# Text basis of a two-modality forward pass: whole turns rounded in floating point on VectorE, subtracted on GpSimd

### What is the reference?

```python
def text_branch(...):
    ...
    amps = amps * ctx[:, :, None]
    lp = locality_shapes[byte_sequence]
    byte_pos = jnp.linspace(0.0, 1.0, S, dtype=jnp.float32)
    center = byte_pos[None, :] + lp[..., 0] * 0.05
    xd = continuous_positions[:, None, :] - center[..., None]
    amp_scale = jax.nn.sigmoid(lp[..., 2])
    phase = lp[..., 3] * jnp.pi
    abs_w = jnp.abs(lp[..., 1])
    TWO_PI = 2.0 * jnp.pi
    basis_total = jnp.zeros((B, S, P), dtype=jnp.float32)
    for s in range(N_SCALES):
        width = abs_w * multiscale_widths[s] + 1e-05
        z = xd / width[..., None]
        basis = jnp.exp(-0.5 * z * z) * jnp.cos(phase[..., None] + TWO_PI * z)
        basis_total = basis_total + basis * (amp_scale[..., None] * scale_weights[s] ** 2)
    semantic_field = jnp.einsum('bsp,bsd->bpd', basis_total, amps)
```

### What was edited?

VectorE converted the turns to whole numbers (int32) in `kb` and subtracted them from the turns in place. Now it adds and then subtracts 1.5 * 2^23 in one floating-point instruction, which leaves the rounded turns in `kb`, and GpSimd subtracts `kb` from the turns. GpSimd does this for unit m + 1 at the head of its loop's turn m, ahead of the turn's other entries: the two small loads at m = 4 and m = 6 and the sums of unit m. VectorE's rounding waits until GpSimd has read `kb` of the unit before.

```diff
--- before.py
+++ after.py
@@ -37,6 +37,7 @@
 CH = S // T
 E, EP = 6, 3
 EPS = 1e-5
+ROUND = 1.5 * 2.0 ** 23
 TWO_PI_IN = 2 * np.pi * (1 - 2.0 ** -21)
 NS = 8
 NW = 8
@@ -158,7 +159,7 @@
         conv2_act = sem("conv2_act"); ctx_mm = sem("ctx_mm"); emb_mm = sem("emb_mm"); emb_out = sem("emb_out")
         tvec = sem("tvec"); tact = sem("tact")
         tail_in = sem("tail_in"); text_in = sem("text_in")
-        pos_in = sem("pos_in"); pos2_in = sem("pos2_in"); xd_ready = sem("xd_ready"); r_done = sem("r_done"); squared = sem("squared")
+        pos_in = sem("pos_in"); pos2_in = sem("pos2_in"); xd_ready = sem("xd_ready"); r_done = sem("r_done"); whole = sem("whole"); squared = sem("squared")
         exp_done = sem("exp_done"); sin_done = sem("sin_done"); product = sem("product"); e_free = sem("e_free")
         summed = sem("summed"); field_mm = sem("field_mm"); field_sb = sem("field_sb"); field_tr = sem("field_tr")
         field_out = sem("field_out"); vch = sem("vch"); dstep = sem("dstep"); pstep = sem("pstep")
@@ -387,7 +388,16 @@
                         pool.wait_ge(pstep, 16 * l + 2 * t + 2)
                         G(basis[:, :], basis[:, :], e[:, 0:S], ALU.add).then_inc(summed, 1)
 
+                def fraction(m):
+
+                    r = rb[:, m % 2, :]
+                    pool.wait_ge(whole, 16 * l + m + 1)
+                    G(r, r, kb[:, :], ALU.subtract).then_inc(r_done, 1)
+
+                fraction(0)
                 for m in range(UNITS):
+                    if m + 1 < UNITS:
+                        fraction(m + 1)
                     if m == 4:
 
                         pool.wait_ge(h_ready, 16 * l + 16)
@@ -495,7 +505,7 @@
             link(V.tensor_tensor(amps[:, :, :], embt[:, :, 0:D], bc(amp, D), ALU.mult))
             V.tensor_copy(tv[:, 9], amp).then_inc(tvec, 1)
 
-            CHAINED = 32
+            CHAINED = 16
 
             def basis_part(l, stage_name, step, chained):
 
@@ -525,8 +535,8 @@
                                               ALU.mult, ALU.add)
                     chain(ins)
                 if "r" in part:
-                    chain(V.tensor_copy(kb[:, :].bitcast(I32), r))
-                    V.tensor_tensor(r, r, kb[:, :].bitcast(I32), ALU.subtract).then_inc(r_done, 1)
+                    dve.wait_ge(r_done, 16 * l + m)
+                    V.tensor_scalar(kb[:, :], r, ROUND, -ROUND, ALU.add, ALU.add).then_inc(whole, 1)
                 if "p" in part and m:
                     e, r = eb[:, (m - 1) % 2, :], rb[:, (m - 1) % 2, :]
                     dve.wait_ge(exp_done, 16 * l + m)
```

### Where does the old version spend its time?

The page is one execution under the profiler, slowest core; times in us unless marked ns, Lnnn a source line. Parts: engine busy times, 40 slices in busy tenths (PEclk is TensorE's granted clock), DMA queues, the critical chain, the costliest instruction groups (busy, mean ns, idle before and its releaser), DMA issues.

```text
span 1272.2 us, 27308 instructions
## 1 busy us (share of the span) xinstructions
PE 1082.5 (85%) x10542; PEld 659.1 (52%) x10542; DVE 766.6 (60%) x1162; ACT 665.2 (52%) x883; POOL 173.5 (14%) x164
## 2 busy tenths in 40 slices
PE   7999979888688978589989597988869996897896
PEld 3455668544458734349744266764423322375275
DVE  2001758658667847686858675775873542453567
ACT  2222256677865677774667775566787213001610
POOL 1000012212102211201212201221232000000022
PEclk9777888899799889698989888789979998765998
DMA  2000746740146860045851035561000000000001
GB/s 73 20 16 1 221 151 238 184 158 1 43 115 238 230 196 1 11 126 183 267 157 78 1 95 176 206 172 40 1 34 1 0 3 2 1 1 1 1 13 26
DMA packets 45097, 110.57 MB, mean 87 GB/s; under 512 B 9929, under 2 KB 9929, under 8 KB 44809
## 3 DMA queue, kind: packets, MB, share of 16 engines
q1 hardware_dynamic: 35296, 90.74, 22.1%
q10 hardware_dynamic: 9216, 16.78, 5.6%
q0 software_dynamic: 448, 1.19, 0.3%
HBM read 73.83 MB, written 1.18 MB: 59 GB/s over the span
## 4 chain that ended last, share of the span: by engine, by line
PE 54%; issue 21%; DVE 11%; ACT 5%; POOL 4%; DMA 4%; DVEq 1%; POOLq 0%; SPq 0%; ACTq 0%
PE bank L1161 8%; PE bank L1146 6%; PE bank L1113 4%; PE bank L1321 3%; PE bank L1049 3%; PE bank L1188 3%; PE bank L1123 3%; PE bank L1038 2%; PE bank L1445 2%; PE bank L1365 2%; DVE eb L536 2%; PE bank L1296 2%; PE bank L1067 2%; DMA abuf<-stage 2%; POOL eb L386 2%
## 5 line engine op out<-in xcount | busy, mean ns | idle before, releaser
L1230 PE MATMUL bank<-cst,abuf 128*128 128x256 f32 x512 | 133.0, 403 | 20.4 <-ACT hbuf L923 10.6
L1161 PEld LDWEIGHTS bank<-big 128*64 128x64 f32 x4096 | 134.2, 145 | 18.1 <-issue 18.1
L1161 PE MATMUL bank<-big 128*64 128x16 f32 x4096 | 137.6, 214 | 7.0 <-issue 6.8
L583 DVE BATCH_NORM_STATS2 stats<-hbuf 128x6 f32<-128x512 f32 x128 | 85.1, 688 | 89.5 <-ACT hbuf L923 86.4
L1230 PEld LDWEIGHTS bank<-cst,abuf 128*128 128x128 f32 x512 | 93.8, 195 | 85.4 <-issue 46.5
L524 DVE TENSOR_SCALAR rb<-xd,tv 128x512 f32<-128x512 f32 x128 | 107.7, 882 | 17.1 <-DVE xd L518 12.8
L851 ACT ACTIVATE eb<-xd,tv 128x512 f32<-128x512 f32 x128 | 85.3, 714 | 48.9 <-POOL basis L388 40.1
L382 POOL TENSOR_TENSOR basis<-eb 128x512 f32<-128x512 f32 x32 | 41.4, 1293 | 493.0 <-DVE eb L536 439.8
L1146 PE MATMUL bank<-cst,abuf 128*64 128x64 f32 x2048 | 83.2, 253 | 17.0 <-DMA abuf<-stage 15.1
L1146 PEld LDWEIGHTS bank<-cst,abuf 128*64 128x64 f32 x2048 | 79.7, 167 | 21.9 <-DMA abuf<-stage 18.8
L862 ACT ACTIVATE rb<-rb 128x1024 f32<-128x1024 f32 x64 | 67.6, 1057 | 42.4 <-DVE rb L529 31.3
(11 more groups left out here) (270 smaller groups left out, 1671.1 us busy)
## 6 DMA issues: line engine op xcount, KB each, us to landing
big<-wspec SPq DMA_DIRECT2D x128, 512.0 KB, 5.6
abuf<-stage SPq DMA_DIRECT2D x64, 256.0 KB, 3.4
abuf<-big ACTq DMA_DIRECT2D x64, 256.0 KB, 4.2
abuf<-toks SPq DMA_DIRECT2D x8, 256.0 KB, 3.6
abuf<-ctail SPq DMA_DIRECT2D x1, 1036.5 KB, 4.8
posb<-pos SPq DMA_DIRECT2D x4, 256.0 KB, 3.2
posb<-pos POOLq DMA_DIRECT2D x4, 256.0 KB, 7.6
out<-tok SPq DMA_DIRECT2D x8, 128.0 KB, 2.0
```

Of the source, the lines that this page charges most:

```text
L583: V.bn_stats(stats[:, q, :], hbuf[:, q % BP, 512 * (q // BP):512 * (q // BP + 1)]).then_inc(o_stats, 1)
L1161: ins = mm(banks[p % 2][64 * i:64 * i + 64, :].rearrange("p (b k r) -> p k b r", b=B, r=2)[:, kx], wring[:, n % NW, 512 * i + C * k:512 * ...
L1230: ins = mm(banks[OB[(2 * pair + hh) % NO]][:, 256 * h:256 * (h + 1)], abuf[:, 2 * xg + h, P * (2 * jj + hh):P * (2 * jj + hh + 1)], c("idf ...
```

### How long did it take before?

| | us |
|---|---|
| median of 3 runs | 1275.21 (1274.27 to 1275.42) |
| the profiled execution | 1273.85, its span 1272.2 |

### What did the forecast say?

The prediction took TensorE as the busiest engine (85%), with the chain of waits crossing between engines. It summed 16 + 6 - 9 = +13 to 1288 us, 8 times in 10 between 1274 and 1303.

### Faster or slower?

Run time went up by 1.8%.

| | us |
|---|---|
| before, median of 4 runs | 1275.32 (1274.27 to 1276.83) |
| changed, median of 4 runs | 1297.79 (1295.69 to 1302.42) |
| ratio | 1.018, 95% interval 1.0151 to 1.021 |

The account below looks back on a forecast made before the run.

Parts of the forecast that it names:

- a late load: In the mix, the second load of the positions issues 4.4 us later and delays TensorE in four layers: +16 us.
- the output stage: Sin comes about 1.4 us later in odd units, part comes back: +0.5 us for each of some 12 pairs, +6.
- relief of VectorE: In the mix, subtracts leaving VectorE shorten its stretches of the chain: of 78 us, 9 credited, so -9.
- The give-back: In output-stage pairs, part of Sin's delay of about 1.4 us returns because the sums start earlier, leaving +0.5 us each.
- The rounding costs what the conversion did: On VectorE, the rounding should cost about as much as the conversion to whole numbers, 0.683 us.
- the 2.5 that was estimated: On GpSimd, the subtract of 1024 columns takes 2.5 us, estimated from 1.27 us for 512; 160 us in all.

### Why the prediction had the side and range right, and its steps wrong

The forecast was 1288 us (1274 to 1303), slower; measured were 1297.79 us. Its sum was +16 us for a late load, +6 for the output stage, -9 for relief of VectorE. Its largest term returned nothing clear of noise when it was undone, and the main cause had no term at all, so it is in good part luck that the time fell into the range.

**Main cause: the product is held while GpSimd's subtract reads.** The change took 64 subtracts of 1.226 us off VectorE, 78 us; the 128 products of Exp and Sin grew from 742 to 1368 ns, 80.5 us, and VectorE was busy 769.0 us after 766.6. In the output stage a pair of products takes 3.12 us beside the subtract and 1.40 us without it, and each of the 54 products that were held ended 0.55 us after the subtract did. With GpSimd's subtract replaced by writes of the same length (2.44 us after the rounding, 2.43 with the subtract), so that it read almost nothing, the products were back at 742 ns, Sin waited as long as before that edit, and the kernel took 1276.07 us, 1.0066 of the kernel before in place of 1.018: about 15 of the 22 us (5 to 24 by the ends of the two intervals, 1.0018 to 1.0114 and 1.0151 to 1.021). Those writes also let 15.0 us go in the four output stages (278.7 to 263.7), 3.9 in the forward transforms and 4.9 in the mixes. The forecast had no term for this: it counted GpSimd's subtract as free of cost to VectorE. A warning stood in the trace of before. VectorE's turns `rb<-xd`, which read one tile, took 2.78 us for two instructions beside GpSimd's sums and 1.00 us where GpSimd was idle (start us, us, what):

```profile
625.84 2.78 DVE L524 TENSOR_SCALAR rb<-xd,tv 128x512 f32<-128x512 f32 x2 [0.27 <-DVE eb L536]
...
636.74 1.00 DVE L524 TENSOR_SCALAR rb<-xd,tv 128x512 f32<-128x512 f32 x2 [0.37 <-DVE xd L518]
```

The Trainium skill, page "SBUF — State Buffer", section "Who interferes with whom", states that a VectorE instruction with two SBUF inputs contends with a GpSimd instruction that reads SBUF and not with one that only writes it. Its section "SBUF: two separate sides" states that whichever starts first has the shared ports for its whole instruction and the other fully blocks. (SBUF is the on-chip memory in which these tiles lie.) The runs agree: beside the reading subtract single products took up to 2880 ns and ended only after it, beside the memsets none took over 774 ns. The same page's rule in the other direction agrees as well: a GpSimd subtract of 4 columns that met a product took 0.73 us in place of 0.20.

**The step on the load's order failed.** The forecast said that the second load of the positions, which GpSimd now issues behind its subtract for unit 7 (of a layer's 16 pieces of text work), would come 4.4 us later in each layer and carry TensorE with it, +16 us. VectorE's wait for the load grew by 7.8 us in all (6.9 to 14.7). With the loads put back ahead of that subtract the wait was 3.7 us and the kernel took 1296.14 us, 1.0204 of before: nothing clear of noise returned. With the writes of the subtract's length the wait was 19.0 us, and the kernel was faster all the same. The issue did come 4.2 us later, in the mix that was looked at; what failed was to charge the full delay in each layer to the wait and to TensorE. That the work around the wait shifts too is the likely reason, and is not shown. Of the layers' stages only the mixes shortened by more than 0.4 us in the trace with the loads put back, by 5.8 us, and the products were shorter in it too (1323 ns).

**The output stage was mis-sized.** The forecast gave it +6 us, 0.5 for each pair of units, by Sin's lateness of 1.4 us less what the earlier sums give back; measured were +17.1 us (261.6 to 278.7). Sin's wait in odd units rose from 2.0 to 3.2 us, close to what was said. The give-back did not come, as the sum had to wait for the held products: it started 4.40 us after the rounding began, where it had been 3.94 us, and 3.07 us with the write-only work. The reason given, that ScalarE is nearly full there, does not fit either: it was busy 49.3 of 65.4 us. From one odd unit's square to the next is 21.38 us (715.76 to 737.14), 19.86 before (693.17 to 713.03) and 20.04 with the write-only work of the same length (692.47 to 712.51). So 1.34 of the 1.52 us per pair are the held products and what follows from them, and the lateness of Sin against the relief of VectorE is left with 0.18. What follows includes the turns: the sums came early enough not to meet them, and in the four output stages the turns took 25.9 us in place of 34.8 (36.7 before).

**Lateness matters still.** When the write-only work was cut from 2.44 to 1.18 us after the rounding, the ratio fell from 1.0066 to 0.9861 and the output stages from 263.7 to 245.6 us. Before, the subtract ended 1.26 us after the conversion. So, without held products, the extra 1.2 us of lateness more than uses up what VectorE's relief gives (1.0066); with about the lateness of before, the relief is worth 1.4% (0.9861). In that kernel too the turns of the output stages were no longer held, so this relief is more than the subtract that left.

**The relief in the mix was not there.** The forecast credited 9 us; the mixes went from 361.3 to 369.5 us. VectorE was no less busy, as the products took back what it had saved. But even where it was, the mix gained nothing: with the products free the mixes took 364.6 us at the subtract's length and 361.4 us with the short write. The gain of that last kernel lay in the output stages (261.6 to 245.6) and the forward transforms (153.7 to 148.9), so the forecast had put the relief in the wrong stage. How much of the mix's 8 us is the load, the products or the granted clock is open: mixes of one kernel differ by up to 8 us. With the subtracts of the output stage back on VectorE, the output stages were back at 262.2 us, but the kernel stood at 1.0175 of before (1.0105 to 1.0244); so the traces' division between the stages is not confirmed by the times.

**What held.** The rounding costs what the conversion did (0.682 after 0.683 us; rounding alone gives 1.0002 of before), and GpSimd's subtract took 2.35 us for the 2.5 that was estimated.

### What carries over to other kernels?

Work moved from VectorE to GpSimd is not free if a VectorE instruction that GpSimd can hold falls in its time. Here those were the product, which reads two tiles, beside GpSimd's subtract, and the turns, which read one, beside its sums; the batch norm's statistics were not held. Look at what VectorE runs right behind the instruction that releases GpSimd, and price the move with that instruction held to GpSimd's end. The busy time of the engine that was to be relieved is the first thing to read afterwards: if it hasn't fallen, the saving went into longer instructions. A wait that grows by some microseconds is not yet a cost: put the order back before charging it.

### What did the hardware show?

- GpSimd's subtract of 128x1024 f32 took 2.354 us (median), VectorE's 1.226: 1.9 times as long.
